# Attention sums of a graph network: one-hots as stationary operand, halves of the array, and a turning matmul

**Profiler page.** The page is one execution under the profiler, slowest core; times in us unless marked ns, Lnnn a source line. Parts: engine busy times, 40 slices in busy tenths (PEclk is TensorE's granted clock), DMA queues, the critical chain, the costliest instruction groups (busy, mean ns, idle before and its releaser), DMA issues. The chain is left out here.

```text
span 2785.5 us, 39241 instructions
## 1 busy us (share of the span) xinstructions
PE 2364.9 (85%) x13967; PEld 1935.9 (69%) x13968; DVE 1637.5 (59%) x3602; ACT 1225.8 (44%) x2932; POOL 808.6 (29%) x848
## 2 busy tenths in 40 slices
PE   6999999899999988777878787788777878786799
PEld 5999999445454678667777777777777777775444
DVE  5999999000000299856766676677666667664300
ACT  4999999000000188533434443443444434433400
POOL 3000000000000000035656665666555556550000
PEclk7999999899999999977888887888887888877799
DMA  4345445887878185243334334334334334432386
GB/s 103 114 145 165 148 150 152 298 275 272 283 264 299 42 154 118 50 122 105 110 105 132 111 113 129 111 107 138 107 107 129 108 107 124 119 103 63 114 287 198
DMA packets 450138, 409.29 MB, mean 147 GB/s; under 512 B 198650, under 2 KB 346980, under 8 KB 449930
## 3 DMA queue, kind: packets, MB, share of 16 engines
q1 hardware_dynamic: 406116, 298.75, 35.2%
q0 software_dynamic: 38656, 106.27, 12.9%
q10 hardware_dynamic: 5158, 1.61, 0.3%
HBM read 275.48 MB, written 110.58 MB: 139 GB/s over the span
## 5 line engine op out<-in xcount | busy, mean ns | idle before, releaser
L1633 POOL DMA_INDIRECT l_kv_rows<-rows_kv,src_i x784 | 780.6, 996 | 549.8 <-issue 220.4
L1818 PE MATMUL psum<-w_onehot,w_lo_weighted 128*128 128x225 f32 (+4 forms) x1960 | 456.0, 384 | 74.3 <-issue 73.5
L1818 PEld LDWEIGHTS psum<-w_onehot,w_lo_weighted 128*128 128x128 f32 x1960 | 408.6, 239 | 131.6 <-issue 112.2
L1086 PE MATMUL psum<-l_dense_in,l_h_rows 128*128 128x512 f32 (+1 forms) x870 | 349.5, 548 | 0.0
L744 PE MATMUL psum<-w_onehot,w_lo_weighted 128*128 128x225 f32 (+4 forms) x1960 | 340.4, 320 | 4.6 <-DVE w_onehot L717 4.6
L1717 DVE TENSOR_SCALAR w_onehot<-psum,blk_key 128x225 f32<-128x225 f32 (+4 forms) x980 | 338.1, 387 | 0.0
L744 PEld LDWEIGHTS psum<-w_onehot,w_lo_weighted 128*128 128x128 f32 x1960 | 320.1, 191 | 8.0 <-DVE w_onehot L717 4.6
L1661 ACT ACTIVATE w_lo_weighted<-w_lo,blk_w 128x128 f32<-128x128 bf16 x980 | 307.7, 393 | 0.0
L1809 PE MATMUL psum<-l_onehot,l_exp_scores_messages 128*128 128x64 f32 x1568 | 222.1, 286 | 99.7 <-issue 99.2
L764 ACT ACTIVATE w_lo_weighted<-w_lo,blk_w 128x128 f32<-128x128 bf16 x882 | 273.8, 397 | 21.8 <-DVE w_lo L710 20.5
L1809 PEld LDWEIGHTS psum<-l_onehot,l_exp_scores_messages 128*128 128x128 f32 x1568 | 207.1, 205 | 99.0 <-issue 98.8
(11 more groups left out here) (282 smaller groups left out, 3052.3 us busy)
## 6 DMA issues: line engine op xcount, KB each, us to landing
l_dense_in<-dense_w SPq DMA_DIRECT2D x105, 1280.0 KB, 6.4
dense_w<-w_columns SPq DMA_DIRECT2D x25, 1600.0 KB
dense_w<-w_columns SPq DMA_DIRECT2D x12, 3200.0 KB, 12.8
counts<-w_count_columns SPq DMA_DIRECT2D x25, 800.0 KB
l_dense_in_early<-dense_w SPq DMA_DIRECT2D x15, 1280.0 KB, 6.5
l_kv_rows<-rows_kv,src_i POOLq DMA_INDIRECT x784
l_q_window<-rows_q SPq DMA_DIRECT2D x196, 32.0 KB
rows_kv<-w_columns SPq DMA_DIRECT2D x5, 640.0 KB
```

The costliest lines, as they stand in the source:

```text
L1086: last = nc.tensor.matmul(ps[i % 4][:, 0:w], HR[:, l % 2, h, :], slot(u)[:, h % HS, 0:w], start=(h == 0), stop=(h == NB - 1 and not own), ...
L1633: pool.indirect_dma_start(out=KV[:, k, t, :], out_offset=None, in_=t_kv, in_offset=bass.IndirectOffsetOnAxis(ap=srcI[:, g, t:t + 1], axis= ...
L1818: last = nc.tensor.matmul(B_PS[j % 2][:, a:a + n], BLW[:, j % SL, t, :], BOH[:, j % SL, o:o + n], start=(t == 0), stop=(t == TB - 1), skip ...
```

**Old kernel.**

- time, median of three (lowest to highest): 2503.36 us (2500.68 to 2509.64)
- span of the profiled execution: 2785.5 us
- granted TensorE clock, mean of the span: 0.890
- 1400 to 2200 us (inside the loop): TensorE matmul busy: 316.77 + 316.18 us
- the same: VectorE busy: 274.31 + 275.48 us
- the same: ScalarE busy: 167.00 + 165.54 us
- the same: GpSimd busy: 243.22 + 238.41 us
- the same: granted clock of the two halves: 0.83, 0.84

**Reference program.**

```python
Q = (x @ Wq).reshape(N, N_HEADS, D_HEAD)
K = (x @ Wk).reshape(N, N_HEADS, D_HEAD)
V = (x @ Wv).reshape(N, N_HEADS, D_HEAD)
E = (edge_attr @ We).reshape(-1, N_HEADS, D_HEAD)
score = K[src_idx] * Q[dst_idx] * (1.0 / np.sqrt(D_HEAD)) * E
score = jnp.exp(jnp.clip(jnp.sum(score, axis=-1, keepdims=True), -5.0, 5.0))
msg = V[src_idx] * score
wV = jax.ops.segment_sum(msg, dst_idx, num_segments=N)
Z = jax.ops.segment_sum(score, dst_idx, num_segments=N)
h_attn = (wV / (Z + 1e-06)).reshape(N, D_MODEL)
```

**Patch.** The one-hots become the stationary operand (64 columns), and messages and exponentials stand side by side as the moving operand (128 + 8 columns). Even tiles sum into partitions 0 to 63, odd tiles into 64 to 127, in 8 matmuls. ScalarE copies the result out of PSUM (spreading each head's sum to 16 columns), and two matmuls with a stacked pair of identities as moving operand turn it and add the two halves; TensorE does this in the next round, behind the first block. VectorE's add takes their result. ScalarE's second exponential is 64 wide, no longer 1,024.

```diff
--- before.py
+++ after.py
@@ -1546,12 +1546,16 @@
                 OHT = sb("l2_onehot_t", [P, 2, 4, P])
                 PR = sb("l2_products", [P, TILES, D])
                 SC = sb("l2_scores", [P, 2, 3, TILES * HEADS])
-                EXM = sb("l2_exp_scores_messages", [P, 2, 2, TILES, D])
-                EX, MSG = EXM[:, 0, :, :, :], EXM[:, 1, :, :, :]
+                MC = D + HEADS
+                MEB = sb("l2_messages_exps", [P, NP])
+                ME = MEB[:, 0:2 * TILES * MC].rearrange("p (q t c) -> p q t c", q=2, t=TILES)
+                MSG, EX = ME[:, :, :, 0:D], ME[:, :, :, D:MC]
+                TS = sb("l2_window_sums", [P, 2, 2 * D])
+                FOLD = sb("l2_fold", [P, W])
 
 
                 KVR = BAS.rearrange("p a h e -> p (a h e)").rearrange("p (b d) -> p b d", d=2 * D)
-                QR = EXM.rearrange("p a q t d -> p (a q t d)")[:, 0:NP]
+                QR = MEB[:]
                 RS = sb("l2_inv_std", [P, NB])
                 c_pe, c_act, c_dve, _, inv = centre("ln2", HT, QR, RS)
                 QR = QR.rearrange("p (b d) -> p b d", d=D)
@@ -1566,13 +1570,14 @@
                 BLW = sb("w3_lo_weighted", [P, SL, TB, P])
 
                 T_PS, IOTA, Q_PS, S_PS, B_PS = ps[0], ps[1], big_ps[:, 2:4, :], [ps[4], ps[5]], [ps[6], ps[7]]
-                E_AT = 2 * W
+                E_AT, BACK = MC, 4 * W
 
                 a_set, a_iota, a_exz = sem("l2_bases"), sem("l2_iota"), sem("l2_exps_z")
                 a_g, a_qw = pair("l2_kv_in", NS), pair("l2_q_in", NS)
-                a_oh, a_t, a_oht, a_q, a_pr, a_sc, a_ex, a_msg, a_sum, a_add = (
+                a_oh, a_t, a_oht, a_q, a_pr, a_sc, a_ex, a_msg, a_sum, a_ts, a_back, a_add = (
                     sem(f"l2_{s}") for s in ("onehots", "turned", "turned_read", "q_picked", "products_made", "score_steps", "exps",
-                                             "messages_made", "summed", "added"))
+                                             "messages_made", "summed", "sums_copied", "sums_turned", "added"))
+                a_fold = sem("l2_fold_made")
 
                 def rows(i):
 
@@ -1650,8 +1655,16 @@
                             if g >= 2:
                                 act.wait_ge(a_add, g - 1)
                             nc.scalar.activation(S_PS[g % 2][:, E_AT:E_AT + TILES * HEADS], SC[:, g % 2, 2, :], ACT.Exp).then_inc(a_ex, 1)
-                            nc.scalar.activation(EX[:, g % 2, :, :].rearrange("p t (h d) -> p (t h) d", d=DH),
-                                                 SC[:, g % 2, 2, :, None].to_broadcast([P, TILES * HEADS, DH]), ACT.Exp).then_inc(a_exz, 1)
+                            nc.scalar.activation(EX[:, g % 2, :, :], SC[:, g % 2, 2, :].rearrange("p (t h) -> p t h", h=HEADS),
+                                                 ACT.Exp).then_inc(a_exz, 1)
+
+                        def sums_out(g):
+                            act.wait_ge(a_sum, g + 1)
+                            if g >= 2:
+                                act.wait_ge(a_back, g - 1)
+                            nc.scalar.copy(TS[:, g % 2, 0:D], S_PS[g % 2][:, 0:D])
+                            nc.scalar.copy(TS[:, g % 2, D:2 * D].rearrange("p (h d) -> p h d", d=DH),
+                                           S_PS[g % 2][:, D:MC, None].to_broadcast([P, HEADS, DH])).then_inc(a_ts, 1)
 
                         def weights(j):
                             act.wait_ge(b_lb, j + 1)
@@ -1681,6 +1694,8 @@
                         nc.scalar.copy(IOTA[:, 0:BLK * NB], iota400[:, 0:BLK * NB]).then_inc(a_iota, 1)
                         turned(0)
                         for g in range(NR):
+                            if g:
+                                sums_out(g - 1)
                             if g + 1 < NR:
                                 turned(g + 1)
                             weights(2 * g)
@@ -1689,6 +1704,7 @@
                                 columns(2 * g - 1)
                             weights(2 * g + 1)
                             columns(2 * g)
+                        sums_out(NR - 1)
                         columns(NBK - 1)
                         used = NBK % 8 * BLK
                         nc.scalar.activation(BAS[:, 0, :, used:P], iota400[:, None, 0:P - used].to_broadcast([P, NB, P - used]), ACT.Copy,
@@ -1721,15 +1737,16 @@
                         def add(g):
                             b = dve.value_load(basei[0:1, g:g + 1], min_val=0, max_val=LAST)
                             s = S_PS[g % 2]
-                            dve.wait_ge(a_sum, g + 1)
+                            dve.wait_ge(a_back, g + 1)
                             if g:
                                 dve.wait_ge(a_add, g)
                             else:
                                 dve.wait_ge(q_z, 1)
-                            V.tensor_tensor(ACZ[:, :, bass.ds(b, W)], ACZ[:, :, bass.ds(b, W)], s[:, 0:2 * W].rearrange("p (z w) -> p z w", z=2),
+                            V.tensor_tensor(ACZ[:, :, bass.ds(b, W)], ACZ[:, :, bass.ds(b, W)], s[:, BACK:BACK + 2 * W].rearrange("p (z w) -> p z w", z=2),
                                             ALU.add).then_inc(a_add, 1)
 
                         V.tensor_scalar(basef[:], base0[:], float(LAST), None, ALU.min).then_inc(a_set, 1)
+                        V.tensor_tensor(FOLD[:], ident[:, 0:W], ident[:, W:2 * W], ALU.add).then_inc(a_fold, 1)
                         dve.wait_ge(a_set, 1)
                         V.tensor_copy(basei[:], basef[:]).then_inc(a_set, 1)
                         c_dve(dve)
@@ -1802,12 +1819,22 @@
                             pe.wait_ge(a_msg, g + 1)
                             if g >= 2:
                                 pe.wait_ge(a_add, g - 1)
-                            for t in range(TILES):
-                                nc.tensor.matmul(s[:, 0:W], MSG[:, g % 2, t, :], OH[:, g % 3, t, :], start=(t == 0), stop=(t == TILES - 1))
                             pe.wait_ge(a_exz, g + 1)
                             for t in range(TILES):
-                                last = nc.tensor.matmul(s[:, W:2 * W], EX[:, g % 2, t, :], OH[:, g % 3, t, :], start=(t == 0), stop=(t == TILES - 1))
+                                a = t % 2 * W
+                                last = nc.tensor.matmul(s[a:a + W, 0:MC], OH[:, g % 3, t, :], ME[:, g % 2, t, :],
+                                                        start=(t < 2), stop=(t >= TILES - 2), skip_group_check=True)
                             last.then_inc(a_sum, 1)
+
+                        def back(g):
+
+                            s, q = S_PS[g % 2], g % 2
+                            if g == 0:
+                                pe.wait_ge(a_fold, 1)
+                            pe.wait_ge(a_ts, g + 1)
+                            nc.tensor.matmul(s[:, BACK:BACK + W], TS[:, q, 0:D], FOLD[:], start=True, stop=True)
+                            nc.tensor.matmul(s[:, BACK + W:BACK + 2 * W], TS[:, q, D:2 * D], FOLD[:],
+                                             start=True, stop=True).then_inc(a_back, 1)
 
                         def block_(j):
                             pe.wait_ge(b_oh, j + 1)
@@ -1840,11 +1867,13 @@
                                 turn(g + 1)
                             if g:
                                 block_(2 * g - 1)
+                                back(g - 1)
                             if g + 1 < NR:
                                 pick(g + 1)
                             block_(2 * g)
                             sums(g)
                         block_(NBK - 1)
+                        back(NR - 1)
                 retire()
 
 
```

**Estimate beforehand.** It took TensorE's in-order queue to pace the attention loop, though not alone, with the gathers' floor near 10 us a round; two fifths of about 150 us, 60 us, gave 2443 us, range 2365 to 2512.

**Outcome.** Slower: a run takes 0.73% more time than it did.

The changed kernel takes 2521.23 us (median; 2519.06 to 2525.38) against 2504.45 us for the kernel before: ratio 1.0073, interval 1.005 to 1.0096. It is slower by 17 us, where 60 us less was forecast.

A forecast was written before the change was run, and what follows sets the result against it.

The forecast's parts named there:

- the saving on TensorE: Attention loop: TensorE loses 0.9 to 2.0 us per round, 90 to 195 us over 98 rounds, if it alone sets the pace.
- The eight gathers: Attention loop, GpSimd: 8 x (1.00 + 0.26 us between them), 10 us a round.
- The two turning matmuls: Attention loop, TensorE: they add about 0.45 us, an estimate from four records at 0.11 us.
- The extra copies on ScalarE: Attention loop: two copies replace a wide exponential of 1.04 us on ScalarE, off the limit.
- the 282 us: Unprofiled time below profiled span; if all in the attention loop, a round is 10.3 us, almost on the gathers' floor.
- two fifths of a saving of 150 us: Attention loop: of about 150 us saved on TensorE, two fifths, 60 us, counted as reaching the kernel's time.
- The waits it read: Attention loop: VectorE's add waits for the sums; gathers and exponentials wait for turned one-hots behind them in TensorE's queue.
- the 60 us of saving that was to reach the time: Whole kernel: two fifths of about 150 us saved in the attention loop, for a time of 2443 us.
- 9.2 us of VectorE: Attention loop: VectorE is busy 9.2 us a round.
- the longer way of the sums: Attention loop: add waits for copy and second TensorE pass; round grows 0.3 us, time 2533 us; slower overall: chance 0.17.

**Why the prediction was wrong.**

**Main cause: TensorE did not set the round.** In an undisturbed execution of the kernel before, GpSimd issues the 784 gathers of the loop back to back, with 0.30 us between them and 1.7 us of 800 spent waiting for TensorE; a round is 10.46 us. The change takes work off TensorE (707.6 to 556.3 us busy of 800), and the gathers stay back to back at 10.54 us a round. What it saves becomes idle time of TensorE.

**What was right.** The forecast sized the saving on TensorE at 0.9 to 2.0 us a round; with six gathers of eight in both kernels, at a granted TensorE clock of 1.00, it measured 1.87 us. The eight gathers were put at 10 us a round; with one input of a VectorE instruction read from PSUM, which frees them of what holds them up, they measured 10.03 us in the old loop and 10.01 in the new. That the sum came out so well is in part luck: it has 1.00 us for a gather and 0.26 between two, which measured 0.95 and 0.30. The two turning matmuls were put at 0.45 us and measured 0.60. The extra copies on ScalarE cost nothing, as forecast: its work fell from 419.5 to 389.2 us of 800.

**The step that failed.** The prediction saw that if all of the 282 us by which the profiled execution was longer lay in this loop, a round would be 10.3 us, almost on the floor of the gathers; it then counted two fifths of a saving of 150 us all the same. Nearly all of the 282 us did lie there: the gathers took 1303.8 us, first start to last end, in that execution and 1025.3 us in an undisturbed one, 278.6 us less. The waits it read, VectorE's add for the sums and the gathers for turned one-hots, belonged to that execution: in the other VectorE does not wait at the add at all (0.0 us in 77 rounds), and of 800 us the gathers wait 1.7 for one-hots, not 108.9. So the term that failed is the 60 us of saving that was to reach the time: it measured nothing. The right sum was 10.46 less 10.0 us of floor, 0.46 us a round or some 44 us at most, and that room is no queue of TensorE's but the stretching of gathers, single gathers held up by a VectorE instruction (below), which the change does not take away.

**The second floor.** Even with a quarter of the gathers left out, the change gains nothing: 2350.6 us before and 2355.5 us after. VectorE is busy 350.0 of 350 us in both, at 8.9 us a round. The prediction had this figure too, as 9.2 us of VectorE.

**Where the 17 us come from.** Between the undisturbed profile of the kernel before and that of the changed kernel the span grows by 16.2 us: 5.7 before the first gather, 7.4 over the gathers, 1.0 less from there to the last add, and 4.0 behind it.

- The 7.4 us are stretched gathers. A gather that starts while VectorE makes the one-hot of source rows from two SBUF inputs is held up until near the end of that instruction (1.73 us instead of 0.95 in the worst place of the changed kernel). The time of gathers beyond 0.947 us sums to about 44 us before and 52 us after. That the new order of work brings more gathers against VectorE's instruction (129 over 1.0 us before, 139 after) is the likely reason, not shown by itself; and the size is known to a few us only, as the changed kernel with nothing but 45 waits added took 1028.9 us for its gathers, not 1032.7. With one input of VectorE's instruction read from PSUM, no gather is stretched, the loops take 982.9 and 981.0 us, and the 17 us by which the times differ become 11. The Trainium skill, page "SBUF — State Buffer", section "Who interferes with whom", has a VectorE instruction with two SBUF inputs contend with a GpSimd instruction that reads SBUF; the trace agrees, with 0.947 us a gather once one input comes from PSUM. The same section has the order of issue decide which of the two is blocked; here VectorE's instruction took 0.81 to 0.84 us even behind a gather that had begun, and with six gathers of eight 91 gathers that had begun 0.2 us ahead of it took 1.86 to 1.95 us, so only the gather was seen to lose, and the measurement decides.
- Behind the loop, 5.5 us are code, more than the 4.0 us by which that part grows in all. TensorE's program is shorter, so the code of the last stage begins elsewhere in a packet of 16 KB, and two packets arrive before its first matmul there, not one: TensorE is idle ahead of it for 22.2 us against 16.7. With 45 long-fulfilled waits put into its program, which restores the place within a packet, one packet arrives, the idle time is 17.1 us, and the kernel takes 2513.7 us in one run, against 2519.1 to 2525.4 without them. The Trainium skill, page "Runtime: NRT & Kernel Launch", section "Instruction fetch mechanics", has code come in 16 KiB blocks, and has a taken branch to code outside the blocks at hand wait for a fetch. The trace's packets of 16,384 bytes agree with the first; no run here shows the second by itself.
- The 5.7 us before the loop lie in unchanged code and begin with TensorE's first normalization, whose matmuls take 7.91 us against 5.64. The kernel before, with six gathers of eight, shows the same without the change: 7.99 us for those matmuls, and the first gather at 1213.7 us, as late as the changed kernel's 1213.8. The kernel before itself started its gathers at 1208.1 us in one profile and at 1211.6 us in another. So this need not be the change's doing; but all four profiles with the change start late (1213.2 to 1216.5 us), and how much of it is the change's is open.

The forecast named the longer way of the sums as the strongest way to be slower, by 0.3 us a round. The kernel is slower, but not by that: VectorE never waits at its add in the changed kernel (0.0 us idle in 76 rounds), and without stretched gathers its loop is not longer than the old one (981.0 against 982.9 us).

**What to carry to other kernels.**

Before a saving on one engine is priced, add up each other engine's work in a round: here GpSimd's 10.0 us stood above TensorE's 9.3 (707.6 us of 800, in a round of 10.46 at a granted clock of 0.92), and with a quarter of the gathers left out VectorE's 8.9 us still stood above TensorE's 8.5 (333.7 us of 350, at a granted clock of 1.00), so no saving on TensorE could count. When a profiled execution is a tenth longer than the timed ones, its waits are not the kernel's: see first which of them would vanish if the excess lay in the stage of the change. And where gathers set the pace, look at what holds single gathers up: reading one input of one VectorE instruction from PSUM took the kernel before from 2506.7 to 2458.6 us, where taking 151 of 708 us of work off TensorE gave nothing.

**What the runs showed of the hardware.**

- Matmuls that alternate between the two column halves of the array ran faster for each moving column: in the changed kernel 8 float32 matmuls with 64-column weights and 136 moving columns took 1.11 us, 1.02 ns a column, where five with 128-column weights and 170 moving columns on the mean took 1.50 us right after them, 1.76 ns a column. Whether the halves overlap or the narrower weights do it is open.
- A gather that GpSimd issues was held up by a VectorE instruction with two SBUF inputs, and the other way was not seen: gathers took up to 1.95 us instead of 0.95, the instruction 0.80 to 0.85 us in the loop, whichever began first.
- The length of TensorE's program alone moved the idle time ahead of a stage far behind the change by 5 us (22.2 to 17.1 us with 45 waits added that wait for nothing), through the place of its code within a 16 KB packet.
